# One cast at a time, then two, and the gate's weights first, in an attention and mixture-of-experts layer

## The diff under test

GpSimd's queue gets the load of the gate's weights ahead of the two weight matrices of 4 MB (f32) that it stood behind. Counted from 0, casts 1 to 24 now each wait for the cast before them to land, and casts from 25 on for the one two before them, where each waited for the one four before. Cast 24 also waits until TensorE has turned 24 token tiles (`t_lt`).

```diff
+CAST_ALONE = 24
 ...
+            g.dma_start(out=gw_sb[:, :, :],
+                        in_=gw_d.rearrange("(hc p) e -> p hc e", p=128)).then_inc(d_gw, 16)
             weight(wq_r, wq_d, d_wq)
             weight(wk_r, wk_d, d_wk)
-            g.dma_start(out=gw_sb[:, :, :],
-                        in_=gw_d.rearrange("(hc p) e -> p hc e", p=128)).then_inc(d_gw, 16)
             g.wait_ge(d_wq, 16)
             g.wait_ge(d_wk, 16)
 ...
             def cast(i):
-                if i >= 4:
-                    g.wait_ge(d_cast[i % 4], 16 * (i // 4))
+                if 0 < i <= CAST_ALONE:
+                    g.wait_ge(d_cast[(i - 1) % 4], 16 * ((i - 1) // 4 + 1))
+                elif i > CAST_ALONE:
+                    g.wait_ge(d_cast[(i - 2) % 4], 16 * ((i - 2) // 4 + 1))
+                if i == CAST_ALONE:
+                    g.wait_ge(t_lt, 24)
                 e, c = i // 8 % NE, i % 8
```

## What the kernel has to compute

```python
xn = _layernorm(x)                       # x: (32, 2048, 1024) f32
y = einsum('bsh,oh->bso', xn, W_qkv).reshape(..., 3);  q, k, v = y[..., 0], y[..., 1], y[..., 2]
attn = softmax(einsum('bqh,bkh->bqk', q, k) / sqrt(1024))
s = einsum('bqk,bkh->bqh', attn, v) @ W_out.T
gates = softmax(xn @ gate_W)             # 8 experts
tk_g, tk_i = top_k(gates, 2);  tk_g = tk_g / (sum(tk_g) + 1e-8)
cw = sum(one_hot(tk_i, 8) * tk_g)
f = xn
for e in range(8):                       # W1: (8, 1024, 2048), W2: (8, 2048, 1024)
    f = f + cw[:, e:e+1] * (relu(xn @ W1[e] + b1[e]) @ W2[e] + b2[e])
out = x + s * silu(f)
```

## Baseline

| what | us |
|---|---|
| median of 3 runs | 3982.83 |
| lowest and highest | 3977.84, 4001.19 |
| profiled execution, its own time | 3963.9 |
| its span, slowest of 8 cores | 3962.3 |
| TensorE busy in the span | 3640.9 (92%) |

### One profiled run, no edit

How to read it: one execution, slowest core, us unless ns; L and a number is a source line. 1 busy time by engine, 2 the same in 40 slices (tenths; PEclk the granted TensorE clock), 3 DMA queues, 4 the chain that set the end, 5 groups by cost and what they waited for, 6 DMA issues and landing times.

```text
span 3962.3 us, 61377 instructions; the slowest of 8 cores (3944.7 to 3962.3 us)
## 1 busy us (share of the span) xinstructions
PE 3640.9 (92%) x23602; PEld 2170.6 (55%) x23602; DVE 1175.3 (30%) x2180; ACT 1141.7 (29%) x2355; POOL 802.9 (20%) x766
## 2 busy tenths in 40 slices
PE   5676788999989999999999999999999998889987
PEld 2232344444556676767666666767676644444443
DVE  3222455653211111111111111111111007760786
ACT  1121232223312222222222222222222335553454
POOL 0000011110012112121212122121212004540554
PEclk9787899999999999999999999999999999999998
DMA  9999999980241716226161251614311407870776
GB/s 185 153 167 162 153 173 171 121 130 19 70 141 49 245 49 213 81 69 224 57 236 52 96 194 65 229 59 170 123 54 53 151 16 253 264 249 1 232 247 217
DMA packets 166363, 554.24 MB, mean 140 GB/s; under 512 B 41792, under 2 KB 42048, under 8 KB 161472
## 3 DMA queue, kind: packets, MB, share of 16 engines
q0 software_dynamic: 94560, 322.74, 35.6%
q1 hardware_dynamic: 71520, 227.57, 17.1%
HBM read 978.94 MB, written 204.47 MB: 299 GB/s over the span
## 4 chain that ended last, share of the span: by engine, by line
PE 68%; DMA 19%; DVE 8%; issue 3%; POOL 1%; ACT 1%; another core or an unknown queue 1%; DVEq 0%; SPq 0%; POOLq 0%; ACTq 0%
PE pb L644 24%; PE pb L627 24%; DMA xa<-x 11%; DMA r<-y_scr,pos_i 4%; PE pb L528 4%; PE pb L548 4%; PE pb L561 4%; PE pb L602 3%; DVE oldf L1094 3%; DVE r L1094 2%; DVE asc L945 2%; PE pb L616 2%; DMA gw_sb<-gw 1%; PE pb L473 1%; DMA xn_scr<-spare 1%
## 5 line engine op out<-in xcount | busy, mean ns | idle before, releaser
L644 PE MATMUL pb<-r 128*128 128x512 bf16 x4544 | 993.8, 379 | 0.0
L858 ACT ACTIVATE r<-pb,b1g 128x256 bf16<-128x256 f32 x1136 | 477.3, 470 | 1569.3 <-PE pb L627 1569.3
L644 PEld LDWEIGHTS pb<-r 128*128 128x128 bf16 x4544 | 442.0, 98 | 520.6 <-issue 2.2
L627 PE MATMUL pb<-oldf,r 128*128 128x256 bf16 x4608 | 511.4, 273 | 0.0
L627 PE MATMUL pb<-xa,r 128*128 128x256 bf16 x4480 | 494.8, 273 | 0.0
L602 PE MATMUL pb<-r,attnT 128*128 128x512 bf16 x2048 | 466.8, 386 | 18.9 <-ACT attnT L802 18.9
L627 PEld LDWEIGHTS pb<-oldf,r 128*128 128x128 bf16 x4608 | 450.2, 98 | 59.5
L561 PE MATMUL pb<-r 128*128 128x512 bf16 x2048 | 470.4, 389 | 2.6 <-ACT r L779 2.6
L627 PEld LDWEIGHTS pb<-xa,r 128*128 128x128 bf16 x4480 | 438.4, 98 | 58.2
L257 POOL DMA_INDIRECT r<-w2s,widx x71 | 70.5, 993 | 1680.5 <-ACT r L858 1433.0
L602 PEld LDWEIGHTS pb<-r,attnT 128*128 128x128 bf16 x2048 | 200.4, 99 | 260.7 <-issue 40.2
(11 more groups left out here) (150 smaller groups left out, 2626.0 us busy)
## 6 DMA issues: line engine op xcount, KB each, us to landing
y_scr<-r SPq DMA_DIRECT2D x142, 512.0 KB, 2.8
xa<-x SPq DMA_DIRECT2D x128, 512.0 KB, 7.2
w1s<-w POOLq DMA_DIRECT2D x64, 512.0 KB, 23.6
w2s<-w POOLq DMA_DIRECT2D x64, 512.0 KB, 22.5
out<-xa SPq DMA_DIRECT2D x64, 512.0 KB, 5.1
s_scr<-s_sb SPq DMA_DIRECT2D x32, 256.0 KB, 11.8
s_sb<-s_scr SPq DMA_DIRECT2D x32, 256.0 KB
xn_scr<-xntm SPq DMA_DIRECT2D x31, 256.0 KB, 19.9
```

The costliest lines, as they stand in the source:

```text
L627: o = t.matmul(pb[hd % 4 // 2][:, (hd % 2) * UT:(hd % 2 + 1) * UT], W1[j % 2][:, hc * DH + hd * 128:hc * DH + (hd + 1) * 128], xT[j % 2][: ...
L644: o = t.matmul(pb[4 + 2 * ti + half][:, :], hbuf[:, hd, ti * 128:(ti + 1) * 128], W2[j % 2][:, hd * H + half * 512:hd * H + (half + 1) * 512],
L858: s.activation(hbuf[:, hd, :], pb[hd % 4 // 2][:, (hd % 2) * UT:(hd % 2 + 1) * UT], AF.Relu, bias=b1g[:, j % 2, hd:hd + 1]).then_inc(a_h, 1)
```

## A guess before measuring

The prediction took the DMA engines to bound the kernel up to about 870 us. From 3983 us it took 95 for casts alone and pairs, and 5 for the gate's weights first: 3883 us, range 3830 to 3940.

## Measured

The edit saved 4.0% of the run time.

The changed kernel took 3828.15 us (median of 5 runs) against 3982.83 us: a ratio of 0.960, 95% interval 0.957 to 0.963. In one of the changed kernel's five runs (3922.85 us) and one of the old kernel's (4489.38 us) the chip was in a slower state, and the ratio leaves these two out. The profiled execution took 3831.21 us, with a span of 3829.6 us on its slowest core. That span is 133 us shorter than the one of before. The rest of the 155 us between the medians is not in the traces: the profiled execution of before, at 3963.9 us, was itself 19 us under its median.

The account below looks back on a forecast made before the run.

Parts of the forecast that it names:

- DMA bounds the kernel up to about 870 us, and moving casts behind the tiles pays: Up to about 870 us DMA sets the pace; moving casts to where it is nearly idle saves about 200 us at most.
- About 15 casts, or 90 us, leave the first stretch: Before the 32 turned tiles: 24 casts alone, 10 us each, last until about 330 us instead of 230.
- Pairs give the loads some more room: Later casts, two in flight, still nearly fill DMA but ease the loads; with the casts alone, 95 us from both.
- The gate's weights first give some 5 us: At the start: the 31.8 us wait goes, but the folds still need both weight matrices behind, so only some 5 us.
- The casts' end limits the gain; the last lands near 900 us and attention still fits: Before the experts' gathers: last cast near 900 us, first gather slides from 865.5 to about 900, attention ends near 975.
- The way to the other side: 15 us for a cast alone: Pairs take 8 us each, last cast lands at 1,282 us, experts some 210 us late, about 4,190 us; slower 0.06.

## Looking back

### Why the prediction was right in kind and too small in size

The main cause of the 155 us is the number of casts in flight beside the tiles. While four were in flight, the DMA engines moved one packet of casts for each packet of tiles (6,695 to 6,707 from 100 to 391 us). A tile's load took 32.1 us to land, the normalization waited 134.5 us for loads, and TensorE was busy only 192 of these 291 us. With one cast in flight the casts got 2,584 packets beside 6,768, the normalization waited 4.5 us, and the first stretch, up to the gate logits of tile 32 of the 64 (counted from 0), ended at 271 us instead of 391. With two in flight, the second stretch, up to the logits of tile 63, took 273 us instead of 320 on the slowest cores, and 278 instead of 311 in the median of the eight. With the casts behind the first 24 put back to four in flight, the second stretch took 360 us and the kernel 0.977 of its old time instead of 0.960; with pairs from the first cast to the last it took 0.968.

The Trainium skill, page "DMA: Bandwidth & Descriptors", section "Queues, rings and completion order", states that each DMA engine takes turns between the queues that have work, a packet at a time. The two packet counts, equal to 0.2% at four in flight, agree with it in the first stretch; in the second they were 11,272 and 10,575.

The step of the prediction that failed is the size of one term: it gave 95 us to the casts alone and the pairs together, 90 and 5 of them. The two stretches became 120 and 33 us shorter in the median of the cores (120 and 47 on the slowest), and some of that was given back ahead of the experts. Step by step:

- *DMA bounds the kernel up to about 870 us, and moving casts behind the tiles pays.* Right up to the last tile, at 711 us. From there to 845 us the DMA engines were still full, almost only with casts, and TensorE was busy 133 of 134 us at a granted clock of 1.00. The same 554.24 MB were moved, and the last tile came 168 us sooner in the trace of the slowest cores.
- *About 15 casts, or 90 us, leave the first stretch.* Too small: 32 casts left it. The count was made over a fixed time (24 casts until 330 us instead of until 230), but what has to be counted is casts per stretch of tiles: 51 were issued before tile 32's logits and 19 are now. A stretch that gets shorter also lets in fewer casts, and that feeds back. It became 120 us shorter. The price of a cast alone was sized well: 10 us was taken, and 24 of them lasted from 96.9 to 322.9 us, 9.4 each. The 25th went out as soon as the one before had landed, so the change's wait for 24 turned tiles held nothing back.
- *Pairs give the loads some more room.* Five of the 95 us were left for them; measured, the second stretch fell by 33 us in the median of the cores and by 47 on the slowest. This is as large a part of the miss as the casts alone. The step looked at TensorE's idle time from 500 to 700 us, 27 us, and not at the whole second stretch, which began at 391 us: there TensorE was busy only 261 of 320 us, at a clock of 0.93.
- *The gate's weights first give some 5 us.* They give none that can be measured: moved alone they gave a ratio of 1.0014 (0.9964 to 1.0065). The wait for them fell from 31.8 to 8.9 us, and a wait of 21.9 us for the key weights took its place.
- *The casts' end limits the gain; the last lands near 900 us and attention still fits.* Half right. The last landed at 910 us, near the forecast. But attention, forecast to end near 975 us, ended at 928 and could have ended sooner: TensorE waited 19 us for gathers behind the casts. Here the gain is at its limit. On the two cores of the changed kernel where the second stretch was longest, 289 and 291 us, TensorE did not wait for the gather of tokens, and the next stretch took 398 and 397 us, as before; where it was shortest, 266 and 267 us, the next took 416 and 422, and the experts began at 948 to 965 us on all eight. With all casts one at a time the tiles were done 27 us sooner, TensorE then waited 160 us for the last cast, and the kernel took 0.989 of its old time.
- *The way to the other side: 15 us for a cast alone.* It didn't come. Alone beside the tiles a cast took 9.4 us, and with the tiles done 6.4 (64 casts from 617.4 to 1023.3 us).

The sum in the trace of the slowest cores: 120 + 47 saved, 19 given back to the wait for the casts and some 6 to the last store of attention, which took 17.0 us to land instead of 11.3 now that the gathers run beside it. That is 143 us at the experts' first output matmul, against the 100 forecast. In the median of the cores it is 120 + 33 saved and 16 given back, or 137 us. The time of 3828 us lies 2 us under the range that was given, less than the spread of the four runs behind the ratio (3821.76 to 3831.21); the gain itself was half as large again as forecast.

### What to carry to other kernels

Where a background stream of DMA shares the engines with loads that something waits for, the number of its transfers in flight is the throttle: count what it moves per unit of the foreground's work, not per us, since a shorter foreground lets in less of it. Then look where the throttled stream ends beside the point that needs it. Here both sides were measured: four in flight throughout and one in flight throughout are both slower than 24 alone and then pairs, which ends within 20 us of that point. Pairs throughout come within 1% of it, and no other depth or number was tried. In this kernel an early wait taken away from one small transfer came back as a wait for the large one behind it.

### What was not expected of the hardware

Casts of equal bytes slow the loads by different amounts. In the kernel before, all in the attention of sequence 0 and with four in flight, beside W1 casts (400 to 470 us) and beside W2 casts (560 to 700 us):

```profile
q0 software_dynamic: 1704, 6.20, 73.8%
q1 hardware_dynamic: 1709, 4.39, 25.2%
...
xa<-x SPq DMA_DIRECT2D x5, 512.0 KB, 38.2
```

```profile
q0 software_dynamic: 5624, 10.84, 69.6%
q1 hardware_dynamic: 5219, 13.13, 32.6%
...
xa<-x SPq DMA_DIRECT2D x12, 512.0 KB, 23.6
```

A W1 cast writes rows of 2048 elements and a W2 cast rows of 1024; a packet of the first moved 3.6 KB (6.20 MB by 1704) and one of the second 1.9 KB. A packet of casts took 0.49 us of an engine beside W1 (73.8% of 16 engines' 70 us, by 1,704) and 0.28 beside W2 (69.6% of 140 us, by 5,624). With a packet of casts for about each packet of the tiles, a tile's load takes 38.2 us beside W1 and 23.6 beside W2. The kernel with 24 casts alone and then four had 45 W1 and 14 W2 casts in its second stretch, where the kernel before had 14 and 35, which fits its 360 us against 320. That the length of the rows is the reason is read from these counts and not shown; no kernel with other rows was run.
